# Tile transpositions moved from TensorE to transposing transfers in a two-attention, two-FFN kernel

**Trace summary.** How to read it: one execution, slowest core, us unless ns; L and a number is a source line. 1 busy time by engine, 2 the same in 40 slices (tenths; PEclk the granted TensorE clock), 3 DMA queues, 4 the chain that set the end, 5 groups by cost and what they waited for, 6 DMA issues and landing times.

```text
span 2908.9 us, 36979 instructions; the slowest of 8 cores (2898.7 to 2908.9 us)
## 1 busy us (share of the span) xinstructions
PE 2438.2 (84%) x13327; PEld 1124.0 (39%) x13546; DVE 1371.8 (47%) x2734; ACT 1502.0 (52%) x1951; POOL 330.7 (11%) x552
## 2 busy tenths in 40 slices
PE   4978889999998748777888989999999999698773
PEld 2545565566665513223333333333333333222221
DVE  3266666565554433456554554553444343222326
ACT  3222232223332202435565776778878888599650
POOL 0000000000000001322121211211110111011001
PEclk9989999999999969988998999999999999899885
DMA  9035342121111045543444333333233232212110
GB/s 295 17 80 131 92 105 66 62 85 58 51 52 37 23 123 156 147 126 119 130 126 137 111 119 124 113 104 124 88 101 130 77 106 75 93 41 71 45 45 29
DMA packets 152832, 277.18 MB, mean 95 GB/s; under 512 B 16657, under 2 KB 107793, under 8 KB 151122
## 3 DMA queue, kind: packets, MB, share of 16 engines
q1 hardware_dynamic: 140576, 248.55, 26.5%
q0 software_dynamic: 10240, 25.70, 4.0%
q10 hardware_dynamic: 1842, 0.54, 0.1%
HBM read 223.89 MB, written 67.37 MB: 100 GB/s over the span
## 4 chain that ended last, share of the span: by engine, by line
PE 62%; DVE 17%; DMA 10%; ACT 5%; issue 4%; POOL 1%; SPq 1%; ACTq 0%; DVEq 0%; POOLq 0%
PE AVB L1467 13%; PE SB L1437 9%; PE SA L766 7%; PE AV L807 6%; PE FB L1160 6%; ACT attB L1444 4%; DMA RB<-r_scr 3%; PE FA L568 3%; PE FA L583 3%; PE FB L1306 3%; DVE bnst L279 3%; PE FB L1235 3%; DMA r_scr<-DN 3%; DVE ff L371 1%; DVE lntA L302 1%
## 5 line engine op out<-in xcount | busy, mean ns | idle before, releaser
L1444 ACT ACTIVATE attB<-SB,negCB 128x1024 bf16<-128x1024 f32 (+3 forms) x1152 | 1153.4, 1062 | 429.4 <-PE SB L1437 424.7
L1467 PE MATMUL AVB<-attB,VB 128*65 128x512 bf16 (+3 forms) x2304 | 678.0, 377 | 44.3 <-DVE U L1487 27.6
L1437 PE MATMUL SB<-qrB,krB 64*128 64x512 bf16 (+3 forms) x2304 | 440.7, 377 | 35.7 <-ACT attB L1444 20.2
L775 ACT ACTIVATE attA<-SA,cst 128x256 bf16<-128x256 f32 x272 | 125.7, 466 | 399.4 <-PE SA L766 365.9
L1467 PEld LDWEIGHTS AVB<-attB,VB 128*65 128x65 bf16 x2304 | 225.0, 114 | 260.3 <-issue 140.6
L1437 PEld LDWEIGHTS SB<-qrB,krB 64*128 64x128 bf16 x2304 | 118.0, 93 | 496.6 <-issue 495.2
L1160 PE MATMUL FB<-BT,wrB 128*128 128x512 bf16 x965 | 275.6, 394 | 18.5 <-DVE kst L1132 8.3
L766 PE MATMUL SA<-qbA,XT 128*128 128x256 bf16 (+1 forms) x2176 | 276.2, 272 | 0.3
L807 PE MATMUL AV<-Va,attA 128*128 128x512 bf16 x997 | 266.0, 388 | 4.2 <-issue 1.0
L766 PEld LDWEIGHTS SA<-qbA,XT 128*128 128x128 bf16 x2176 | 210.8, 99 | 78.0 <-issue 2.7
L1456 POOL TENSOR_SCALAR_AFFINE_SELECT attB<-attB 128x256 bf16<-128x256 bf16 (+1 forms) x256 | 121.9, 480 | 974.7 <-ACT attB L1444 974.3
(11 more groups left out here) (156 smaller groups left out, 2263.1 us busy)
## 6 DMA issues: line engine op xcount, KB each, us to landing
xp<-x SPq DMA_DIRECT2D x64, 512.0 KB, 4.6
xs<-xp SPq DMA_DIRECT2D x32, 512.0 KB, 4.1
wrB<-wk_b_s SPq DMA_DIRECT2D x16, 1024.0 KB, 6.4
wrB<-wq_b_s SPq DMA_DIRECT2D x16, 1024.0 KB, 5.9
wrB<-wv_b_s SPq DMA_DIRECT2D x16, 1024.0 KB, 6.0
RB<-r_scr POOLq DMA_DIRECT2D x64, 256.0 KB, 3.6
wrB<-wo_b_s SPq DMA_DIRECT2D x16, 1024.0 KB, 5.9
xtB<-xs SPq DMA_DIRECT2D x32, 512.0 KB, 5.4
```

Source lines behind the costliest of these rows:

```text
L775: ex = E("scalar", lambda e_: e_.activation(a[:, qo:QA], bk[:, qo:QA], AF.Exp, bias=negC[:, par:par + 1]), mm, neg_ok[c], *att_free[sl])
L1437: mm = E("tensor", lambda e_, h=h: e_.matmul(bk[:, h, qo:512], kr[64 * h:64 * h + 64, s, kc * 128:(kc + 1) * 128], qr[64 * h:64 * h + 64, ...
L1444: ex = E("scalar", lambda e_: e_.activation(att[:, sl, :, qo:512], bk[:, :, qo:512], AF.Exp, bias=negC[i % 2][:, pr:pr + 1]), mm, neg_ok[i ...
L1467: mm = E("tensor", lambda e_, h=h: e_.matmul(AV[0:65, h, qo:512], VB[:, kc, 2 * pr + h, :], att[:, sl, h, qo:512], start=(n == 0), stop=(n ...
```

**Starting point.**

| | before |
|---|---|
| three runs, median | 2931.28 us |
| profiled execution, its own time | 2910.48 us |
| span of the profile (slowest core) | 2908.9 us |
| PE busy | 2438.2 us, 84% |
| ACT busy | 1502.0 us, 52% |
| DVE busy | 1371.8 us, 47% |
| q1 (the transfers issued by SP and ACT), share of 16 engines | 26.5% |
| chain that ended last | PE 62%, DVE 17%, DMA 10%, ACT 5% |

**Computes.**

```python
x = x + attn_a(layernorm(x))      # 16 * 64 wide q, k, v; one softmax over 1024-wide scores, causal
x = x + ffn(layernorm(x))         # 1024 -> 64, a 16-wide relu unit per channel, 64 -> 1024
x = x + attn_b(layernorm(x))      # 16 heads of 64, causal, output projection, residual, layernorm inside
x = x + ffn(layernorm(x))
```

**Modification.** Outside the prologue (the first two chunks of the first half) a tile is transposed by a transfer (`dma_start_transpose`), issued by SP. For `XT` and `lnfT` the LayerNormed tile goes from its SBUF slot to the destination; for `BT` the transfer reads `b_scr` in DRAM and writes `BT` directly. The matmuls against the identity, their PSUM banks and the copies are gone there. In the FFN's chain the projection stands 5.2 us after the second LayerNorm tile (before: 1.6 to the first transposition, 0.2, and 1.8 to the projection). The transposing transfer is put into the queue 0.9 us after its call. The loads of `BT` are issued between the last four value pieces, each when its quarter of `BT` is free; the condition that held the first of them back until the FFN's transpositions were done is gone.

```diff
-    def DL(delay, out, in_, sem, *after, eng="sync"):
+    def DL(delay, out, in_, sem, *after, eng="sync", turn=False):
...
+        def start(e_):
+            if turn:
+                return e_.dma_start_transpose(out=out, in_=in_)
+            return e_.dma_start(out=out, in_=in_)
...
+    cx.trs = [dsem("tr0"), dsem("tr1")]
+
+    def turn_tile(slot, tok, dst, *dst_free):
+
+        o = DL(0.9, dst, cx.lnt[:, slot, :], cx.trs[slot], tok, *dst_free, turn=True)
+        cx.lnt_free[slot] = o
+        return o
...
         def aff(t):
-            st[t] = affine(tiles[t], u, t, st["r"])
-            yield 0.0
-
-        def tr(t):
-            i, tok = st[t]
-            st["e", t] = yield from transpose_tile(
-                i, tok, lnfT[:, :, t * 128:(t + 1) * 128], engs[t], cx.lnf_free)
+            i, tok = affine(tiles[t], u, t, st["r"])
+            st["e", t] = turn_tile(i, tok, lnfT[:, :, t * 128:(t + 1) * 128], cx.lnf_free)
+            yield 0.0
...
-               (0.0, lambda: aff(1), 0.0), (0.85, lambda: tr(0), 1.6),
-               (0.85, lambda: tr(1), 0.2), (0.98, proj, 1.8)]
+               (0.0, lambda: aff(1), 0.0), (0.98, proj, 5.2)]
...
             st[t] = affine(pair(c)[t], 0, t, st["r"])
+            if c >= 2:
+                i, tok = st[t]
+                st["e", t] = cx.turn_tile(i, tok, xt_tile(c, t))
+                xt_ok[c] = [st["e", 0], st["e", t]]
             yield 0.0
...
-            chain = (F[0:9] + T[0:1] + F[9:11] + T[1:2] + F[11:12] + T[2:4] + F[12:14]
-                     + T[4:5] + F[14:16] + T[5:] + F[16:])
+            chain = (F[0:4] + T[0:1] + F[4:5] + T[1:2] + F[5:7] + T[2:4] + F[7:9]
+                     + T[4:] + F[9:])
...
-    bsem = [dsem("bt0"), dsem("bt1")]
+    bsem = [dsem(f"bt{i}") for i in range(4)]
...
         def load(t):
-            i, free = cx.lnt_slot()
             r0 = n * 512 + t * 128
-            st[t] = (i, DL(0.5, lnt[:, i, :], dr["b_scr"][r0:r0 + 128, :], bsem[i], free))
-            yield 0.0
...
+            tok = DL(0.5, BT[:, :, t * 128:(t + 1) * 128], dr["b_scr"][r0:r0 + 128, :],
+                     bsem[t], bt_free[t], turn=True)
+            bt_ok[n] = (bt_ok.get(n) or []) + [tok]
+            yield 0.0
...
-        return (head + ld[0:2] + v[0:2] + tr[0:1] + ld[2:3] + v[2:3] + tr[1:2] + ld[3:4]
-                + v[3:4] + tr[2:4])
+        return head + v[0:1] + ld[0:1] + v[1:2] + ld[1:2] + v[2:3] + ld[2:3] + v[3:] + ld[3:]
...
-                main = ld + kq + with_next_bt(v, i + 2, f_tr)
+                main = ld + kq + with_next_bt(v, i + 2)
```

More of the change, by code:

```diff
@@ L171, in make_ctx @@
     cx.next_off = next_off
-    def DL(delay, out, in_, sem, *after, eng="sync"):
+    def DL(delay, out, in_, sem, *after, eng="sync", turn=False):
+        assert eng == "sync" or not turn
         sem.n += 16
         tok = (sem, sem.n)
+        def start(e_):
+            if turn:
+                return e_.dma_start_transpose(out=out, in_=in_)
+            return e_.dma_start(out=out, in_=in_)
         def go():
@@ L182, in go @@
                     p.wait(eng, t[0], t[1])
-            p.queue_at(eng, lambda e_: e_.dma_start(out=out, in_=in_), sem, 16, tok[1])
+            p.queue_at(eng, start, sem, 16, tok[1])
         defer(delay, go, tok)
@@ L326, in make_ctx, with ffn @@
     cx.transpose_tile = transpose_tile
-    def ffn(tiles, u, ready, engs, stored):
+    cx.trs = [dsem("tr0"), dsem("tr1")]
[3 more added lines that the diff above has]
+        return o
+    cx.turn_tile = turn_tile
+    def ffn(tiles, u, ready, stored):
         st = {}
@@ L430, in ffn @@
         out += [(0.0, store, 0.5)]
-        st["tr"] = lambda: ("e", 1) in st
-        cx.ffn_tr = st["tr"]
         return out
@@ L693, in refill @@
             yield 0.0
+        by_pe = [(0.85, lambda: tr(0), 1.4), (0.85, lambda: tr(1), 0.2)]
         return [(0.0, stats, 0.0), (0.0, rstd, 2.6), (0.0, lambda: aff(0), 1.0),
-                (0.0, lambda: aff(1), 0.0), (0.85, lambda: tr(0), 1.4),
-                (0.85, lambda: tr(1), 0.2), (0.0, refill, 0.0)]
+                (0.0, lambda: aff(1), 0.0)] + (by_pe if c < 2 else []) + [(0.0, refill, 0.0)]
     def f_pieces(c):
@@ L735, in again @@
             yield 0.0
-        return cx.ffn(pair(c), 1, lambda: [x1_ok[c]], ("vector", "scalar"), stored) + [
+        return cx.ffn(pair(c), 1, lambda: [x1_ok[c]], stored) + [
             (0.0, lnb, 0.3), (0.0, lnb_rstd, 2.8), (0.0, lambda: lnb_out(0), 1.0),
@@ L1134, in bt_pieces @@
     def bt_pieces(n):
-        st = {}
         def load(t):
-            i, free = cx.lnt_slot()
             r0 = n * 512 + t * 128
-            st[t] = (i, DL(0.5, lnt[:, i, :], dr["b_scr"][r0:r0 + 128, :], bsem[i], free))
+            tok = DL(0.5, BT[:, :, t * 128:(t + 1) * 128], dr["b_scr"][r0:r0 + 128, :],
+                     bsem[t], bt_free[t], turn=True)
+            bt_ok[n] = (bt_ok.get(n) or []) + [tok]
             yield 0.0
[L1144 to L1152, removed]
+        return [(0.0, lambda t=t: load(t)) for t in range(4)]
     def kq_piece(kind, n, pr):
@@ L1266, in next_pieces, with with_next_bt @@
         return out, v[2:4] + [b2] + v[4:]
-    def with_next_bt(seq_v, n, after=None):
+    def with_next_bt(seq_v, n):
         if n >= NQ2:
             return seq_v
-        ld, tr = bt_pieces(n)
-        if after is not None:
-            ld = [ld[0] + (after,)] + ld[1:]
+        ld = bt_pieces(n)
         head, v = seq_v[:-4], seq_v[-4:]
-        return (head + ld[0:2] + v[0:2] + tr[0:1] + ld[2:3] + v[2:3] + tr[1:2] + ld[3:4]
-                + v[3:4] + tr[2:4])
+        return head + v[0:1] + ld[0:1] + v[1:2] + ld[1:2] + v[2:3] + ld[2:3] + v[3:] + ld[3:]
     xsem = [dsem(f"xb{i}") for i in range(4)]
@@ L1373, in prev_pieces @@
                       (0.0, lambda t=t: norm(t), 1.0), (0.0, lambda t=t: norm(t + 1), 0.5)]
-        engs = ("vector", "vector" if m >= 3 else "scalar")
-        seen = []
         for g in range(2):
             f = cx.ffn([xt[:, 2 * g, :], xt[:, 2 * g + 1, :]], 1,
-                       lambda g=g: [st["x3", 2 * g], st["x3", 2 * g + 1]], engs,
+                       lambda g=g: [st["x3", 2 * g], st["x3", 2 * g + 1]],
                        lambda tok, g=g: stored(g, tok))
-            seen.append(cx.ffn_tr)
             f[0] = f[0][:2] + (2.5,)
             chain += f
-        return [(0.0, load)], ops, chain, seen[1]
+        return [(0.0, load)], ops, chain
     krsem = [dsem("kr0"), dsem("kr1")]
@@ L1522, in emit_phase_b @@
     kq, v = next_pieces(0)
-    ld, tr = bt_pieces(0)
-    start = ld[0:2] + tr[0:1] + ld[2:3] + tr[1:2] + ld[3:4] + tr[2:4]
-    Filler(cx, start + kq + with_next_bt(v, 1)).rest()
+    Filler(cx, bt_pieces(0) + kq + with_next_bt(v, 1)).rest()
     kq_load(0)
@@ L1532, in emit_phase_b @@
         if i >= 1:
-            ld, ops, chain, f_tr = prev_pieces(i - 1)
+            ld, ops, chain = prev_pieces(i - 1)
         if i + 1 < NQ2:
@@ L1562, in emit_phase_b @@
         fill.rest()
-    ld, ops, chain, _ = prev_pieces(NQ2 - 1)
+    ld, ops, chain = prev_pieces(NQ2 - 1)
     Filler(cx, ld + ops[0] + ops[1], chain).rest()
```

**Forecast.** TensorE was taken to bound the kernel over most of its span. Savings of 44 + 25 + 13 = 82 us less 35 given back, net 47, took 2931 to 2884 us, with a range of 2815 to 2985 us.

**Outcome.** The kernel now needs 3.0% more time.

The changed kernel took 3013.77 and 3017.25 us, 1.0295 times the kernel before (95% interval 1.0235 to 1.0355), some 86 us more. Two further runs, in which the cores of one or both dies ran at a lower granted clock, took 3223 and 3262 us and are left out. The two profiled executions differ by 106.8 us of span, more than the 86, since the one of before was faster than its median (2910.48 us).

What follows compares the result with a forecast made beforehand.

Steps and rivals of the forecast that it cites:

- What the transfers cost each FFN pair: Both halves: each of the remaining 29 FFN pairs, covered by other work, gives back 0.4 us, 12 us in all.
- A transposing pair takes about 5 us: Transfers replacing the transpositions: about 5 us for a transposing pair, against some 3 us for transposition and eviction.
- the forecast's own way to the other side: Pairs land 5 us late; TensorE stops at 32 FFN pairs and 8 BT blocks, 200 us; near 3050 us; slower 0.27.
- 44 us saved in full in the first half: First half: 64 tiles' transpositions cost 47.7 us, four tiles stay, so about 44 us go in full.
- 13 us of idle time: First half: TensorE's 23.4 us idle before transpositions falls by about 13, as the in-order engine no longer stops there.
- 25 us saved in the second half: Second half: 25 counted of 45 us of transpositions, since ScalarE's exponentials soon set the pace there.
- Seven hand-overs of `BT` to the next projection, 14 us: Second half: seven times the next projection waits for BT, 2 us each, 14 us given back.
- Busy time taken off TensorE is time off the end: Both halves: transposition time taken off TensorE counted as saved, 44 us in the first half and 25 in the second.
- Three uncovered FFN pairs, 3 us each: Three FFN pairs have no other work to cover their transfers: 3 us each, 9 us given back in all.

**Why the prediction was wrong.**

The forecast was a gain of 47 us, 2931 to 2884. The change cost about 86 (ratio 1.0295). Main cause: the change removed the condition that kept four value projections of the second half back until the block's second FFN group was transposed. That group then ran with almost no other work for TensorE, and with the condition alone put back, and every transposing transfer kept, the kernel took about 2963 us for 3015 (ratio 1.0130 for 1.0295), 48 of the 86 us by the ratios; its second half took 1837 to 1863 us over the eight cores, for 1897 to 1908 without the condition.

*What the transfers cost each FFN pair: 0.4 us for each of 29 covered pairs, 12 in all.* This is the step that failed. TensorE stopped 15 times for `lnfT` (the FFN's transposed input), 142 us in total, where it had waited 58 us for the LayerNorm before the change; the middle blocks of the second half had 9 to 13 us each at their end. The forecast priced the transfer's time and never asked what TensorE would do beside it. The diff answered that: it dropped a condition in the schedule, and that was not priced at all. The transfers were the smaller part of these stops: in one of 13.1 us, 8.4 passed before the first of the pair was issued, in the LayerNorm and other work of VectorE, and 4.7 after. With the condition back the same kind of stop was 3.3 us at most in the middle blocks.

*A transposing pair takes about 5 us.* Right: 4.7 us in the stop just named. Each transfer landed 3.2 to 3.6 us after issue in median for `lnfT` and `XT`, 5.0 for `BT`; plain transfers of the same tiles in the same places, in pieces of 256 bytes, landed in 3.5 to 4.5 and in 4.9. The Trainium skill (Advanced Engine Details and Errata, X-Bar Transpose (TRN2)) says that transposing DMAs there are as fast as regular ones; the trace agrees as to landing, with 5.0 beside 4.9 us for `BT`. With these plain transfers the stops kept their size (119.3 us for 118.9 at the second half's projections), so the forecast's own way to the other side, slow transfers that make the projections wait, named nearly the right time (3050 us) for the wrong reason.

*44 us saved in full in the first half, since TensorE bounds it, and 13 us of idle time.* Wrong. The first half became 38 us longer between its first and last row-sum matmuls, of which each chunk has one group (866.0 to 903.9 us), all of it in its first eight intervals, in which GpSimd's copies of weights from DRAM to DRAM already filled the DMA engines in bursts. The transposing transfers joined those bursts, and x, the LayerNorm slots and `lnfT` came late. With the copies moved away from seven of these intervals, those took 316 to 320 us over the eight cores, against 336 to 357 with the copies there, and 327 to 332 in the kernel before, which took the same time wherever its copies stood (ratio 0.9993). So some 10 us of the saving were there where nothing crowded the transfers; the copies, in their new place, cost the later intervals some 27. Putting the first half's order of pieces back instead changed nothing (1.0279): VectorE's stop of some 35 us for x only became one of 38 us for a LayerNorm tile slot. The 13 us of idle time were 13.5 us of waits for the LayerNorm; the projection took these waits over, at 23.2 us.

*25 us saved in the second half.* Not seen. Even with the condition back the second half took 1852.7 us for 1837.8.

*Seven hand-overs of `BT` to the next projection, 14 us.* The size was about right, not the number: besides the start of the half, TensorE stopped for `BT` twice, 6.3 and 10.9 us.

*Busy time taken off TensorE is time off the end.* The matmuls that went had been 96 us of busy time; busy time fell by 31.5, while the mean granted clock fell from 0.928 to 0.900 and the remaining matmuls took some 64 us longer. This was left out of the sum. How much of it follows from the new stops, and how much from the missing transpositions, no run separates. With the condition back and the copies moved some 0.9% is still lost: against the kernel before with its copies moved alike, by the medians of the eight cores, the later intervals of the first half, which carry the copies, are 26 us longer, the second half 13 us longer, and the first eight intervals 4 us shorter. What part of the 13 us is the clock is open.

*Three uncovered FFN pairs, 3 us each.* The size was about right. From the end of the work before it to the FFN's projection, TensorE had taken 10.6 us at the end of the first half and 15.2 and 7.7 us behind the last block, transpositions and copies included; it now took 12.2, 17.4 and 9.6, about 2 us more each.

**What to carry to other kernels.**

When work leaves the engine that bounds a kernel, list what ran beside it before and what the diff does to the order: here a dropped scheduling condition cost more than half of the loss, while the new transfers landed about as fast as plain ones in their places. A transfer that replaces matmuls joins the queue of all others; look for bursts in which the DMA engines are already full, and for whoever waits for the transfers behind it: in the first intervals this change saved time only with the copies away. Where a reordering only renames a stop, look for the common cause of both names.

**What the runs showed of the hardware.**

In the first seven intervals, with no weight copies in either, the kernel with transposing transfers and the kernel before had about the same idle time on TensorE (medians of the eight cores 48 and 47 us). The one ran 224 matmuls fewer, which had been some 21 us of busy time (an estimate: 224 of the 512 that took 47.7 us in the first half); its busy time was 270 us for 281, at a granted clock of 0.918 for 0.930, a mean of the two levels 1.2 and 2.4 GHz. So about half of the saving was taken back while the clock was lower. On the slowest core of each it was the whole: busy 277.4 us for 277.6, at 0.89 for 0.95. The Trainium skill (TensorE: Matmul & The Clock Gate, Part 1) says that the throttled state is the default and that activity releases it; that the clock is lower where transpositions left the engine agrees with this, but it is one profile of each kernel, and no run here varied the activity alone.

DRAM-to-DRAM copies in bursts of four cost time only beside the transposing transfers: over the eight cores the first seven intervals took 336 to 357 us with both, 316 to 320 with the transposing transfers alone, 327 to 332 with the copies alone and 325 to 331 with neither.

A transposing transfer of a 128 x 1024 tile occupied SP's issue for 1.23 us at least, where a plain one of the second half's loads took 0.32 and the same tiles in plain pieces of 256 bytes 0.6 in median, and up to 6.9 us where the DMA engines were full (their busy share was 1.00 from 1094 to 1108 us). The packets under 512 bytes rose from 16,657 to 147,089, 1,052 for each of the 124 tiles, which is about one per 256 bytes.
